# Attention stage: bf16 key transposes, paired scores on half the rows, 64x64 state blocks, tile loop written out

### What is the reference?

```python
q = (x @ Wq.T).reshape(b, t, NH, HD)      # NH = 16, HD = 64, INNER = 1024
k = (x @ Wk.T).reshape(b, t, NH, HD)
v = (x @ Wv.T).reshape(b, t, NH, HD)
q = _rotary(q, cos, sin)
k = _rotary(k, cos, sin)
k = _ternary_ste(k.reshape(b, t, INNER)).reshape(b, t, NH, HD)   # -1, 0 or 1
v = _ternary_ste(v.reshape(b, t, INNER)).reshape(b, t, NH, HD)
beta = jax.nn.sigmoid(x @ Wb.T + bb)
decay = jnp.exp(jnp.where(causal[None], -jnp.inf, decay_exp))    # alpha[h] ** (i - j)
weights = jnp.einsum('bihd,bjhd->bhij', q, k) * decay[None] * beta_k
out = jnp.einsum('bhij,bjhd->bihd', weights, v)
out = out.reshape(b, t, INNER) @ Wo.T
```

### What does the change do?

Keys are transposed straight from their bf16 tile into a bf16 view of the PSUM bank (`kT16`), without the copy to fp32. The queries are copied once as 128x512. Each head's scores are a product of their own over 64 rows, even heads into bank 3 and odd ones into bank 4. The state is 128x64 for a pair of heads; its products with the queries use 64 rows and 64 columns of the array, and all eight stand ahead of the wait for the weights. The state update's products are 64 columns wide, and VectorE updates a unit's state with two operations instead of eight. The query transposes stand behind the value products. The loop over tiles 1 to 6 is written out.

```diff
-        qbd = [mm.sb(f"q_by_head{c}", [P, HB, 2, P]) for c in range(2)]
+        qf = [mm.sb(f"q_feat{c}", [P, HB, P]) for c in range(2)]
-        k32 = mm.sb("k_fp32", [P, W])
-        wT = [mm.sb(f"wT{c}", [P, UH, P]) for c in range(2)]
+        wT = [mm.sb(f"wT{c}", [P, 2, HB, P]) for c in range(2)]
-        st = [mm.sb(f"att_state{b}", [P, IB, P]) for b in range(B)]
+        st = [mm.sb(f"att_state{b}", [P, IB, HD]) for b in range(B)]
+        ident16 = mm.sb("ident_bf16", [P, P], BF16)
+        kT16 = s.bank[2][:].bitcast(BF16)[:, 0:W]
...
...
...
             step(None, None, (0, 0, 0))
             tile_units(0, None, False)
-            with eng.Fori(0, TB - 2) as k:
+            for k in range(TB - 2):
                 tile_units(k + 1, (k, 1, 1), False)
             tile_units(TB - 1, (TB - 2, 1, 1), True)
             step((TB - 1, 1, 1), None, None)
...
             @block.scalar
             def _(a):
-
                 def step(prev, unit, nxt):
                     if nxt is not None:
...
                         i, b, c = nxt
                         if c == 0:
                             a.activation(xt[b][:], s.xnT[:, bass.ds(i * P + b * T, P)], ACT.Copy).then_inc(xt_done, 1)
-
-                        later(a, scored, n * 2 - 2)
-                        a.activation(k32[:], s.kt[:, bass.ds(i + b * TB, 1), W * c:W * (c + 1)].rearrange("p a c -> p (a c)"),
-                                     ACT.Copy).then_inc(k32_done, 1)
                     if prev is not None:
                         n, c = number(prev), prev[2]
                         a.wait_ge(o_ready, n + 1)
...
                     if nxt is not None:
                         n, c = number(nxt), nxt[2]
                         a.wait_ge(k_turned, n + 1)
-                        a.activation(kf[c][:].rearrange("p j t -> p (j t)"), s.bank[2][:], ACT.Copy).then_inc(kf_done, 1)
+                        a.activation(kf[c][:].rearrange("p j t -> p (j t)"), kT16, ACT.Copy).then_inc(kf_done, 1)
                         a.wait_ge(q_turned, n + 1)
-                        for k in range(2):
-                            rows = slice(HD * k, HD * (k + 1))
-                            a.activation(qbd[c][rows, :, k, :], s.bank[1][rows, :].rearrange("p (j t) -> p j t", t=P),
-                                         ACT.Copy).then_inc(qbd_done, 1)
+                        a.activation(qf[c][:].rearrange("p j t -> p (j t)"), s.bank[1][:], ACT.Copy).then_inc(qf_done, 1)
                     if prev is not None and prev[2] == 1:
                         i, b, c = prev
                         a.wait_ge(f_ready, tile(prev) + 1)
...
             def _(v):
                 for b in range(B):
                     v.memset(st[b][:], 0.0).then_inc(init, 1)
-                for c in range(2):
-                    v.memset(qbd[c][:], 0.0).then_inc(init, 1)
+                v.tensor_copy(ident16[:], s.ident[:]).then_inc(init, 1)
                 def step(prev, unit, nxt):
                     if unit is not None:
                         n, c = number(unit), unit[2]
-                        v.wait_ge(qbd_done, n * 2 + 2)
+                        v.wait_ge(qf_done, n + 1)
                         v.tensor_tensor(qd[c][:], s.bank[1][:].rearrange("p (j t) -> p j t", t=P), s.dt[:, HB * c:HB * (c + 1), :],
                                         ALU.mult).then_inc(qd_done, 1)
                         for k in range(2):
                             v.wait_ge(scored, n * 2 + (k + 1))
-                            v.tensor_tensor(wT[c][:, 4 * k:4 * (k + 1), :], s.bank[3 + k][:].rearrange("p (h t) -> p h t", t=P),
-                                            s.dd[:, UH * c + 4 * k:UH * c + 4 * (k + 1), :], ALU.mult).then_inc(w_done, 1)
+                            heads = s.dd[:, UH * c:UH * (c + 1), :].rearrange("p (j k) t -> p j k t", k=2)
+                            v.tensor_tensor(wT[c][:, k], s.bank[3 + k][:].rearrange("p (j t) -> p j t", t=P), heads[:, :, k, :],
+                                            ALU.mult).then_inc(w_done, 1)
                     if nxt is not None:
                         n, c = number(nxt), nxt[2]
                         v.wait_ge(q_ready, n + 1)
...
                         n = number(prev)
                         v.wait_ge(s_ready, n + 1)
-                        later(v, s_done, n * UH)
-                        for j in range(HB):
-                            for k in range(2):
-                                rows, cols = slice(HD * k, HD * (k + 1)), slice(HD * k, HD * (k + 1))
-                                block_ = st[b][rows, HB * c + j, cols]
-                                v.scalar_tensor_tensor(block_, block_, s.dt[rows, HB * c + j, P - 1:P],
-                                                       s.bank[6][rows, P * j + HD * k:P * j + HD * (k + 1)], ALU.mult, ALU.add).then_inc(s_done, 1)
+                        later(v, s_done, n)
+                        state = st[b][:, HB * c:HB * (c + 1), :]
+                        v.tensor_tensor(state, state, bc(s.dt[:, HB * c:HB * (c + 1), P - 1], 2, HD), ALU.mult).then_inc(s_scaled, 1)
+                        v.wait_ge(s_scaled, n + 1)
+                        v.tensor_tensor(state, state, s.bank[6][:, 0:HB * HD].rearrange("p (j c) -> p j c", c=HD), ALU.add).then_inc(s_done, 1)
                     if nxt is not None:
                         i, b, c = nxt
                         v.tensor_tensor(kend[c][:], s.kt[:, bass.ds(i + b * TB, 1), W * c:W * (c + 1)].rearrange("p a (h c) -> p (a h) c", c=HD),
...
             @block.tensor
             def _(pe):
                 pe.wait_ge(c_in, 32)
                 def turn_queries(nxt):
                     n = number(nxt)
...
                     if unit is not None:
                         n, c = number(unit), unit[2]
                         pe.wait_ge(kf_done, n + 1)
-                        pe.wait_ge(qbd_done, n * 2 + 2)
+                        pe.wait_ge(qf_done, n + 1)
                         later(pe, w_done, n * 2)
                         for j in range(HB):
-                            last = pe.matmul(s.bank[3 + j // 2][:, 2 * P * (j % 2):2 * P * (j % 2 + 1)], kf[c][:, j, :],
-                                             qbd[c][:, j].rearrange("p k t -> p (k t)"), start=True, stop=True)
-                            if j % 2 == 1:
-                                last.then_inc(scored, 1)
+                            for k in range(2):
+                                rows = slice(HD * k, HD * (k + 1))
+                                last = pe.matmul(s.bank[3 + k][:, P * j:P * (j + 1)], kf[c][rows, j, :], qf[c][rows, j, :], start=True, stop=True)
+                                if j == HB - 1:
+                                    last.then_inc(scored, 1)
                     if nxt is not None:
                         n, c = number(nxt), nxt[2]
...
                         pe.wait_ge(xt_done, tile(nxt) + 1)
                         pe.matmul(s.bank[0][:], xt[nxt[1]][:], wq[:, W * c:W * (c + 1)], start=True, stop=True).then_inc(q_ready, 1)
-                        pe.wait_ge(k32_done, n + 1)
                         later(pe, kf_done, n)
+                        i, b, c = nxt
                         for j in range(HB):
-                            last = pe.transpose(s.bank[2][:, P * j:P * (j + 1)], k32[:, P * j:P * (j + 1)], s.ident[:])
+                            k_pair = s.kt[:, bass.ds(i + b * TB, 1), W * c + P * j:W * c + P * (j + 1)].rearrange("p a c -> p (a c)")
+                            last = pe.transpose(kT16[:, P * j:P * (j + 1)], k_pair, ident16[:])
                         last.then_inc(k_turned, 1)
                         if unit is None:
                             turn_queries(nxt)
...
                         later(pe, oT_done, n)
-                        later(pe, s_done, (n - UNITS + 1) * UH)
+                        later(pe, s_done, n - UNITS + 1)
+                        for j in range(HB):
+                            for k in range(2):
+                                rows = slice(HD * k, HD * (k + 1))
+                                pe.matmul(s.bank[5][rows, P * j:P * (j + 1)], st[b][rows, HB * c + j, :], qd[c][rows, j, :],
+                                          start=j == 0, stop=False, skip_group_check=True)
                         pe.wait_ge(vb_done, n + 1)
                         pe.wait_ge(w_done, n * 2 + 2)
                         for j in range(HB):
-                            if j == HB - 1 and nxt is not None:
-
-                                turn_queries(nxt)
-                            pe.matmul(s.bank[5][:, P * j:P * (j + 1)], st[b][:, HB * c + j, :], qd[c][:, j, :], start=True, stop=False)
                             for k in range(2):
                                 last = pe.matmul(s.bank[5][HD * k:HD * (k + 1), P * j:P * (j + 1)], vb[c][:, 2 * j + k, :],
-                                                 wT[c][:, 2 * j + k, :], start=False, stop=True)
```

(24 more changed lines are left out.)

### Where does the old version spend its time?

How to read it: one execution, slowest core, us unless ns; L and a number is a source line. 1 busy time by engine, 2 the same in 40 slices (tenths; PEclk the granted TensorE clock), 3 DMA queues, 4 the chain that set the end, 5 groups by cost and what they waited for, 6 DMA issues and landing times. The chain is left out here.

```text
span 1589.4 us, 22678 instructions
## 1 busy us (share of the span) xinstructions
PE 1264.8 (80%) x7986; PEld 987.6 (62%) x7986; DVE 1087.2 (68%) x1896; ACT 688.3 (43%) x1437; POOL 608.9 (38%) x347
## 2 busy tenths in 40 slices
PE   2569999999984769367769999999976878878785
PEld 1247787778773537332227777777546867777675
DVE  6855666655656422534687888887249999999996
ACT  5553333333332234438863333332344453544533
POOL 0033554333532000024301111110048989888895
PEclk9769999999996669769989999999889899889999
DMA  1000000000000020010000000001100000000000
GB/s 42 15 1 1 0 0 0 0 0 0 0 1 10 1 57 1 1 45 1 0 27 1 0 0 0 0 0 37 50 1 0 1 0 0 0 0 0 0 0 27
DMA packets 16873, 12.75 MB, mean 8 GB/s; under 512 B 3895, under 2 KB 14652, under 8 KB 16700
## 3 DMA queue, kind: packets, MB, share of 16 engines
q1 hardware_dynamic: 16828, 12.18, 2.7%
HBM read 11.12 MB, written 1.05 MB: 8 GB/s over the span
## 5 line engine op out<-in xcount | busy, mean ns | idle before, releaser
L1759 PE MATMUL bank<-diag_recip_z,selected 128*128 128x128 f32 x2048 | 272.5, 293 | 82.4 <-DVE selected L1818 80.2
L1733 POOL TENSOR_TENSOR sums<-sim 128x1024 f32<-128x1024 f32 x128 | 320.3, 2527 | 34.8 <-DVE selected L1818 34.8
L1759 PEld LDWEIGHTS bank<-diag_recip_z,selected 128*128 128x128 f32 x2048 | 256.9, 205 | 108.0 <-DVE selected L1818 98.3
L1818 DVE SCALAR_TENSOR_TENSOR selected<-sums,best,soft 128x1024 f32<-128x1024 f32 x128 | 276.8, 2191 | 4.3 <-issue 2.5
L477 POOL TENSOR_TENSOR off<-at,levels 128x512 f32<-128x512 f32 x80 | 117.4, 1485 | 201.7 <-DVE at L511 163.9
L1782 ACT ACTIVATE soft<-sums,neg_max 128x1024 f32<-128x1024 f32 x128 | 144.9, 1144 | 81.4 <-POOL sums L1733 80.5
L1392 POOL TENSOR_TENSOR vb<-v_tern,beta_k 128x512 f32 (+1 forms) x32 | 33.3, 1042 | 273.3 <-PE bank L1517 233.7
L1166 POOL TENSOR_TENSOR raw<-rope_part 128x512 f32<-128x512 f32 x32 | 42.5, 1329 | 235.5 <-DVE rope_part L1062 235.5
L642 PE MATMUL bank<-tt,off 128*128 128x128 f32 x640 | 93.7, 297 | 5.4 <-DVE tt L533 4.8
L642 PEld LDWEIGHTS bank<-tt,off 128*128 128x128 f32 x640 | 85.6, 210 | 6.9 <-issue 6.9
L579 ACT ACTIVATE rr<-bank 128x512 f32<-128x512 f32 x80 | 47.8, 597 | 95.4 <-PE bank L642 95.4
(11 more groups left out here) (364 smaller groups left out, 2659.0 us busy)
## 6 DMA issues: line engine op xcount, KB each, us to landing
w<-L_ffn_W SPq DMA_DIRECT2D x8, 256.0 KB
x<-L_attn_x SPq DMA_DIRECT2D x2, 512.0 KB, 4.6
wq_bn<-L_ffn_w_q SPq DMA_DIRECT2D x1, 1024.0 KB, 5.0
out<-pk_out SPq DMA_DIRECT2D x4, 256.0 KB, 2.3
wk<-L_attn_WkT SPq DMA_DIRECT2D x1, 512.0 KB, 3.9
wv<-L_attn_WvT SPq DMA_DIRECT2D x1, 512.0 KB, 4.9
wq<-L_attn_WqT SPq DMA_DIRECT2D x1, 512.0 KB, 3.4
wo<-L_attn_WoT SPq DMA_DIRECT2D x1, 512.0 KB, 4.8
```

The costliest lines, as they stand in the source:

```text
L1733: g.tensor_tensor(sums[h % RING][:], bc(sim[u][:, h, :], 2, NK), bc(sim[u][:, PH + h, :], 1, NK), ALU.add).then_inc(sums_done, 1)
L1759: last = pe.matmul(ct[j // 4][:, P * (j % 4):P * (j % 4 + 1)], sel[h % RING][:, P * j:P * (j + 1)], diag[u][:, h, :], start=h == 0 and j % ...
L1818: v.scalar_tensor_tensor(sel[r][:], sums[r][:].rearrange("p i j -> p (i j)"), best[u][:, h, PK - 1:PK], soft[r][:], ALU.is_ge, ALU.mult).t ...
```

### How long did it take before?

| what | value |
|---|---|
| time, median of 3 | 1592.92 us (1591.26 to 1593.97) |
| span of the profiled execution (its own time) | 1589.4 us |
| PE / DVE / ACT / POOL busy over the whole span | 1264.8 / 1087.2 / 688.3 / 608.9 us |
| window 836 to 1110 us (this stage): PE / DVE / ACT busy of 274 | 271.41 / 221.86 / 98.66 us |
| L1464 PE, scores, 256 instructions | 62.4 us, 388 ns each |
| L1507 PE, state times queries, 256 | 56.3 us, 302 ns each |
| L1509 PE, values times weights, 512 | 56.3 us, 298 ns each |
| L1436 DVE, state update on 64x64 blocks, 256 | 71.3 us, 279 ns each |
| L1414 DVE, scores times decay, 64 | 44.3 us, 692 ns each |
| L1058, L1425, L1410, L1440 DVE, once a unit, 128x512 | 0.69 us each |
| L1062 DVE, 128x256, twice a unit | 414 ns each |
| L1372 ACT, queries to halves, 64 | 37.8 us, 591 ns each |
| L1368 ACT, keys out of PSUM (128x512) | 597 ns each |
| four query transposes of a unit (L1453 PE) in the timeline | 0.66 us |

### What was predicted before the run?

TensorE was taken to bound the kernel at 8.49 us a unit, then a 6.5 us circle through the engines. Saving 2.0 us in each of 32 units, 63 in all, gives 1530; 5 given back makes 1535 us, range 1515 to 1560.

### Faster or slower?

The edit saved 3.5% of the run time.

The changed kernel takes 1537.34 us (median of 4 runs, 1533.1 to 1538.46) against 1592.79 us (1591.26 to 1593.97) before: ratio 0.9648, 95% interval 0.9634 to 0.9662, or 55.5 us less. The profiled execution's span is 1531.3 us, against 1589.4. Nearly all of it comes from this stage: the 822 us ahead of it keep 616.71 us of TensorE work (617.68 in 824 us before), the last 475 us keep 368.05 (367.99 in 476). Taken from its own first transfer to the first one of the next phase, the stage lasts 1107.05 - 823.07 = 284.0 us before and 1050.09 - 821.87 = 228.2 after, 55.8 of the 58.1 us between the two profiled spans.

The account below looks back on a forecast made before the run.

Parts of the forecast that it names:

- TensorE bounds the kernel here.: In this stage: TensorE, busy 66.88 of 67 us at full granted clock, sets the unit of 8.49 us; VectorE 55.52.
- Paired products overlap.: Pairs on separate tiles overlap, so the scores, paired on separate rows, fall from 1.73 to about 0.85 us a unit.
- the 1558 that the prediction gave for products that don't overlap: Rival, chance about 0.3: pairs on separate rows don't overlap, scores keep 1.73 us, the circle becomes 7.4, kernel about 1558.
- the 5 us given back: Added to the forecast of 1530 us for dips of the granted clock at TensorE's gaps and for first and last units.
- State and value products, from 3.08 us to 1.7.: TensorE's state and value products, 3.58 us less 0.5 for query transposes, take 1.7 once all sixteen are tiled.
- the 5.6 that the prediction summed up: TensorE's work a unit after the cuts in scores, state and value products, update products and key transposes: about 5.6 us.
- The circle through the queries, 6.5 us a unit.: Scores to rotated queries 4.18 us, their operation 0.69, transposes 0.66, ScalarE's copy 0.60, hand-overs about 0.4: sets the new unit.
- 4.18 us for the way from the scores to the rotated queries: First term of the 6.5 us circle, from the scores' start to the rotated queries, read from the profile before.
- VectorE's update.: Eight blocks at 279 ns become two operations at about 0.41; VectorE's work falls from 7.35 to about 5.75 us a unit.
- The clock.: Gaps in TensorE's work let the granted clock dip now and then; with first and last units, 5 us given back.
- The slow case of the prediction: TensorE's waits halve the granted clock through the stage; with unpaired scores 6.5 us of work become over 9: about 1610.

### Why was the prediction right?

The prediction was 1535 us in a range of 1515 to 1560; measured were 1537.34. The direction and the size were right, but not every step behind them.

**The main cause.** The kernel before was held at 8.40 us a unit of eight heads by two limits of nearly the same length: TensorE's work in its fixed order (8.35 us), and a circle (8.37 on average) from VectorE's state update through TensorE's update products and scores and back through VectorE's decay products and rotation. The change shortens both. TensorE's order falls to about 6.56 us; the circle falls to 7.61 without the shorter update, and with it (0.87 us for 2.46) it no longer holds TensorE up. The unit falls to 6.75 us, which over the stage's 32 units and its two ends gives the 55.5 us. In the kernel before, with the four state products put ahead of the value products and nothing else changed, TensorE's busy time fell from 59.88 to 55.43 us in 60 but the kernel took 1590.1 us; with the state update in four operations and nothing else changed it took 1589.6; with both it took 1572.1. In the changed kernel with the eight-block update put back, it took 1566.2. The other parts were not taken back one by one, except the pairing of the scores (below): what the bf16 key transposes, the narrower update products and the single copy of the queries are worth in the kernel's time stays open.

**"TensorE bounds the kernel here."** Half right. TensorE was busy 66.88 of 67 us, but busy time as drawn hides a wait: its pipelined products' ends reach over the gap. In the trace of before, TensorE's weight loading sits idle for up to 0.31 us ahead of the update products, with the state blocks named as what it waited for, against 0.17 where it waits for nothing; the prediction passed over it. Reckoned by TensorE alone, putting the state products together was worth some 22 us; done alone it gave 2.6.

**Paired products overlap.** Right in mechanism, off in size. The scores were forecast at 0.85 us and take 1.09; with the same sixteen instructions ordered so that neighbours use the same rows they take 1.61 and the kernel 1554.5 us, near the 1558 that the prediction gave for products that don't overlap (a sum that leaves out the 5 us given back in its main one; with them it is 1563). So the pairing is worth 17.2 us here. The Trainium skill says in "TensorEngine Tiling (Array Packing)", section "Key Properties", that different tiles can execute weight loads and matmuls in parallel; the trace agrees, 1.09 against 1.61 us.

**State and value products, from 3.08 us to 1.7.** They take 2.05, and the reason given failed: not the tiling of the state products saves the time. Four full 128x128 products, standing together, took 0.98 us, eight on 64x64 tiles take 1.02. What cost time before was alternating between whole and half tiles: after three of the four groups of value products, the weight load of what comes next shows 0.17 us of idle time. With the four full state products merely put together, the way from the first of them to the update products fell from 3.44 to 2.78 us, query transposes included; the changed kernel, with all sixteen tiled, needs 2.64. The Trainium skill says in "TensorEngine Tiling (Array Packing)", section "Key Properties", also that a change of the tiling mode drains TensorE; the trace agrees, with 0.17 us of idle weight loading at such changes, and none in the kernel with the query transposes moved, where the update products follow value products of their own form. Whole-array work that now stands next to tiled work got longer, the query projection from 0.86 to 0.96 us a unit and the output projection from 0.89 to 1.04; that this is the change of form too is only argued. So TensorE's work is about 6.56 us a unit, not the 5.6 that the prediction summed up: the unit of 6.75 less a wait of 0.19 for ScalarE's copy. Of the difference 0.24 lies in the scores, 0.35 in the state and value products and 0.34 in the two projections and the query transposes (0.50 to 0.59), to which the prediction gave no change.

**The circle through the queries, 6.5 us a unit.** This step failed, and its number was near by coincidence. It was to run from the rotated queries through transposes, ScalarE's copy, scores, decay products and rotation. In the changed kernel the rotated queries are ready at 946.51 and TensorE turns them at 947.44, 0.93 us later, because the value products stand ahead of them in its order. So the unit is TensorE's order, plus a last wait of about 0.19 us for ScalarE's copy, which ends 0.10 us before the scores start: the update products pass to the scores in 0.80 us, and in 0.61 in the kernel with the eight-block update, where the copy is long done. Transposes, copy and scores do follow each other as the prediction has them, but from the scores back to the transposes the way goes through TensorE's own work, not through decay products and rotation. With the transposes put ahead of the value products the unit fell only from 6.75 to 6.60 us, since TensorE then does wait for the rotation. The prediction also kept 4.18 us for the way from the scores to the rotated queries; it is 945.82 - 942.08 = 3.74, since both decay products now follow each other without a gap and the projection is done by then.

**VectorE's update.** Sized well (two operations of 0.42 us for 2.46), but written off as work that bounds nothing. With the rest of the change in place it was worth 28.9 us, the difference between 1566.2 and 1537.3; alone in the kernel before it was worth 3.2.

**The clock.** Forecast to dip now and then through gaps; from 840 to 1050 us it stayed at 1.00, so the 5 us given back for it and for the ends covered part of two errors elsewhere: a unit of 6.75 us and not 6.5, and a start from 8.49 us for all 32 units, the longest of four that average 8.40. Only the stage's start is at 0.50, in both kernels. There the first step between scores took 10.45 us before and 7.28 after; an estimate from the later units, less the output projection that the first one lacks, is 8.35 - 0.89 = 7.46 and 6.75 - 1.04 = 5.71, so the low clock cost about 3.0 and 1.6 us. That 1.4 us of difference need not be the change's: in the changed kernel with neighbouring scores on the same rows the clock rose past 841 us too (0.59 between 840 and 842). The slow case of the prediction, half the clock through the stage, reckoned 6.5 us of work as over 9; at 0.50 the first scores before took 838.61 - 835.07 = 3.54 us instead of 1.73, so 6.5 would be nearer 13. It did not occur.

**The loop.** Writing it out had no term in the sum, and was not undone by itself in the changed kernel. The kernel before with only the shorter state update still has the loop, and its units are all 8.35 or 8.36 us, tile boundaries included, so the loop costs no time that shows there; for the changed kernel it is not shown.

### What carries over to other kernels?

Before counting on a cut in the busiest engine, look for the engine's own small waits: a wait of even 0.14 us in one round of four names a second limit right behind it, and then two cuts that are worth little each (2.6 and 3.2 us here) may be worth 20.7 together. Put products of one tile form next to each other, and products on different rows or columns as neighbours. When an estimate comes out right, still check which circle the trace shows, since the next change will be planned by it.

### What did the runs show of the hardware?

- Sixteen fp32 score instructions on 64 rows (eight products) took 1.09 us with neighbours on different rows and 1.61 us with neighbours on the same rows.
- Two 64x64 products side by side gained nothing over one 128x128 product of block-diagonal weights: 1.02 against 0.98 us for four pairs of heads.
- Sixteen instructions of the update products on half tiles of 64 columns passed to the scores in 0.61 us behind the query transposes (the kernel with the eight-block update) and in 0.56 behind value products of their own form (the kernel with the query transposes moved), against 0.99 us for eight on the whole array; no wait is in these.
- The weight loads showed 0.17 us of idle time at many changes between tile forms, in every kernel run here.
- In the stage's first microseconds the granted clock was at 0.50, to about 841 us before and 836.7 after, and the same scores took 3.54 us there and 1.73 at 1.00.
